# Router logits of the first token half from raw scores mixed by the condition blocks

### Which function is being tuned?

```python
w = weights[conditions]
h = einsum('bct,bcd->bdt', x, w)          # 1024 tokens of 256
logits = h @ gate_w.T                     # 64 logits per token
topv, topi = top_k(logits, 8)
W[token, topi] = softmax(topv)
gate, up = h @ gu_w per expert            # 64 each
out = sum over experts of (silu(gate) * up * W) @ dp_w
out = out + sigmoid(h @ sh_gate1_w.T) * shared_expert(h)
return x + out
```

### Which lines change?

The logits of a token are a sum over its 32 channels' raw scores x times router weights, mixed by the same condition matrix that makes h. For the first half, the kernel now computes the raw scores of the channels (`score_channels`, unsplit float32, from x transposed), copies them to `mixed`, and mixes them with `diag` in four matmuls (`logits_of_mixed`), which puts tokens on partitions at once; the high/low logit product, its copy and its transposes are left only for the second half. x transposed, which the last step also needs, is loaded in two halves, the first at the start of the kernel in place of x of the first half; both halves of x are requested behind the gather. The warm-up is 8 matmuls instead of 16. VectorE's first `router_shift` stands one step earlier.

```diff
--- before.py
+++ after.py
@@ -29,7 +29,7 @@
 QUARTERS = 4
 ROW = CHAN * COND // QUARTERS
 
-WARM_UP = 16
+WARM_UP = 8
 UNITS = 2 * PAIRS
 LAG = 3
 
@@ -87,6 +87,7 @@
 
 
         rw_raw = sb("rw_raw", [128, KC, LOGITS])
+        mixed = sb("mixed", [128, GROUPS // 2, LOGITS])
         rw_hi = sb("rw_hi", [128, KC, LOGITS], f32r)
         rw_lo = sb("rw_lo", [128, KC, LOGITS], f32r)
         top8 = sb("top8", [128, BLOCKS, TOP])
@@ -95,7 +96,7 @@
         denom = sb("denom", [128, 2, 8])
         recip = sb("recip", [128, 2, 8])
         route = sb("route", [128, BLOCKS, EXPERTS + 1])
-        logit_t = sb("logit_t", [LOGITS, TOKENS])
+        logit_t = sb("logit_t", [LOGITS, HALF])
         route_t = sb("route_t", [EXPERTS + 1, TOKENS])
         ident = sb("ident", [128, 128])
 
@@ -122,7 +123,9 @@
         itok_in = sem("itok_in")
         x_in = [sem(f"x_in{h}") for h in range(2)]
         rw_in = sem("rw_in")
-        xt_in = sem("xt_in")
+        xt_in = [sem(f"xt_in{h}") for h in range(2)]
+        mixed_ps_ready = sem("mixed_ps_ready")
+        mixed_ready = sem("mixed_ready")
         gu_in = [sem(f"gu_in{s}") for s in range(2)]
         dp_in = [sem(f"dp_in{s}") for s in range(2)]
         route_in = [sem(f"route_in{s}") for s in range(2)]
@@ -209,8 +212,13 @@
                 sp.dma_start(dp_raw[:, s, :], dp_w[bass.ds(p, 1), :, :].rearrange("a p n -> (a p) n")
                              ).then_inc(dp_in[s], 16)
 
+            def load_xt(half):
+                n = slice(half * HALF, (half + 1) * HALF)
+                sp.dma_start(xt_sb[:, :, n], x_t[:, n].rearrange("(k p) n -> p k n", p=128)).then_inc(xt_in[half], 16)
+
+            load_xt(0)
+            sp.wait_ge(gather_issued, 1)
             load_x(0)
-            sp.wait_ge(gather_issued, 1)
             load_x(1)
             load_gu(0, 0)
             load_gu(1, 1)
@@ -267,7 +275,7 @@
             refill_route(0, 0)
             refill_gu(0, 0)
             refill_dp(0, 0)
-            sp.dma_start(xt_sb[:, :, :], x_t.rearrange("(k p) n -> p k n", p=128)).then_inc(xt_in, 16)
+            load_xt(1)
             refill_route(0, 1)
             refill_gu(0, 1)
             refill_dp(0, 1)
@@ -336,6 +344,9 @@
             for half in range(2):
                 for j in range(2, 4):
                     place_block(act.copy, half, j).then_inc(diag_act_ready, 1)
+            act.wait_ge(mixed_ps_ready, 1)
+            act.activation(mixed[:, :, :], up_ps[:, 0, 0:4 * LOGITS].rearrange("p (b e) -> p b e", b=4), ACT.Copy
+                           ).then_inc(mixed_ready, 1)
 
             def split_gu(i, s, first):
 
@@ -373,10 +384,9 @@
                     act.activation(h_hi[:, k, half * HALF:(half + 1) * HALF], acc[:, 2 * k + half, :], ACT.Copy
                                    ).then_inc(h_hi_ready, 1)
 
-            def logit_t_copy(half):
-                act.wait_ge(logit_t_ps_ready, half + 1)
-                act.activation(logit_t[:, half * HALF:(half + 1) * HALF], acc[0:LOGITS, half, :], ACT.Copy
-                               ).then_inc(logit_t_ready, 1)
+            def logit_t_copy():
+                act.wait_ge(logit_t_ps_ready, 1)
+                act.activation(logit_t[:, :], acc[0:LOGITS, 1, :], ACT.Copy).then_inc(logit_t_ready, 1)
 
             def route_t_copy(half):
                 act.wait_ge(route_t_ps_ready, half + 1)
@@ -412,9 +422,8 @@
             split_gu(0, 0, True)
             h_split(1)
             split_gu(0, 1, True)
-            logit_t_copy(0)
             shared_split_gu()
-            logit_t_copy(1)
+            logit_t_copy()
             split_dp(0, 0, True)
             split_dp(0, 1, True)
             router_exp(0)
@@ -590,9 +599,9 @@
             h_split(0)
             split_gu(0, 0)
             h_split(1)
+            router_shift(0)
             split_gu(0, 1)
             shared_split_gu()
-            router_shift(0)
             split_dp(0, 0)
             split_dp(0, 1)
             router_normalise(0)
@@ -634,7 +643,8 @@
             for j in range(SLOTS - LAG, SLOTS):
                 inter_split(PAIRS // 2 - 1, j)
 
-            dve.wait_ge(xt_in, 16)
+            for half in range(2):
+                dve.wait_ge(xt_in[half], 16)
             for half, k, cols in PIECES:
                 dve.wait_ge(acc_done, 2 * half + k + 1)
                 in_bank = slice(cols.start - half * HALF, cols.stop - half * HALF)
@@ -662,21 +672,38 @@
                                        x_sb[:, gg, k * 128:k * 128 + 128], diag[:, gg, :], start=True, stop=True)
                     mm.then_inc(h_ps_ready, 1)
 
-            def logits(half):
+            def score_channels():
+
+                pe.wait_ge(rw_in, 16)
+                pe.wait_ge(xt_in[0], 16)
+                for b in range(4):
+                    for k in range(KC):
+                        mm = pe.matmul(up_ps[:, 0, b * LOGITS:(b + 1) * LOGITS], xt_sb[:, k, b * 128:b * 128 + 128],
+                                       rw_raw[:, k, :], start=k == 0, stop=k == KC - 1)
+                mm.then_inc(mixed_ps_ready, 1)
+
+            def logits_of_mixed():
+
+                pe.wait_ge(mixed_ready, 1)
+                pe.wait_ge(h_ready, 2)
+                for b in range(4):
+                    mm = pe.matmul(acc[:, 2, b * LOGITS:(b + 1) * LOGITS], diag[:, b, :], mixed[:, b, :],
+                                   start=True, stop=True)
+                mm.then_inc(logits_ready, 1)
+
+            def logits():
 
                 for k in range(KC):
-                    pe.wait_ge(h_ready, 2 * half + k + 1)
-                    n = slice(half * HALF, (half + 1) * HALF)
-                    mm = passes(acc[0:LOGITS, half, :], rw_hi[:, k, :], rw_lo[:, k, :], h_hi[:, k, n], h_lo[:, k, n],
-                                k == 0, k == KC - 1)
+                    pe.wait_ge(h_ready, 2 + k + 1)
+                    mm = passes(acc[0:LOGITS, 1, :], rw_hi[:, k, :], rw_lo[:, k, :], h_hi[:, k, HALF:TOKENS],
+                                h_lo[:, k, HALF:TOKENS], k == 0, k == KC - 1)
                 mm.then_inc(logit_t_ps_ready, 1)
 
-            def logits_transpose(half):
-
-                pe.wait_ge(logit_t_ready, half + 1)
+            def logits_transpose():
+
+                pe.wait_ge(logit_t_ready, 1)
                 for b in range(4):
-                    n = slice((4 * half + b) * 128, (4 * half + b + 1) * 128)
-                    mm = pe.transpose(acc[:, 2 + half, b * LOGITS:(b + 1) * LOGITS], logit_t[:, n],
+                    mm = pe.transpose(acc[:, 3, b * LOGITS:(b + 1) * LOGITS], logit_t[:, b * 128:b * 128 + 128],
                                       ident[0:LOGITS, 0:LOGITS])
                 mm.then_inc(logits_ready, 1)
 
@@ -762,15 +789,15 @@
             with pe.Fori(0, WARM_UP // 4) as _:
                 for _ in range(4):
                     pe.matmul(gate_ps[:, 0, 0:128], ident[:, :], ident[:, :], start=True, stop=True)
+            score_channels()
             condition(0)
             condition(1)
+            logits_of_mixed()
             pe.wait_ge(rw_ready, 1)
-            logits(0)
-            logits(1)
-            logits_transpose(0)
+            logits()
             pe.wait_ge(gu_ready, 1)
             product(0, 0, 0, gate_ps, gate_done)
-            logits_transpose(1)
+            logits_transpose()
             product(0, 0, 1, up_ps, up_done)
             gate_up(0, 1, True)
             route_transpose(0)
```

### Where does the old version spend its time?

The page is one execution under the profiler, slowest core; times in us unless marked ns, Lnnn a source line. Parts: engine busy times, 40 slices in busy tenths (PEclk is TensorE's granted clock), DMA queues, the critical chain, the costliest instruction groups (busy, mean ns, idle before and its releaser), DMA issues.

```text
span 286.6 us, 4459 instructions
## 1 busy us (share of the span) xinstructions
PE 281.0 (98%) x1264; PEld 232.6 (81%) x1264; DVE 185.5 (65%) x261; ACT 117.7 (41%) x219; POOL 109.6 (38%) x75
## 2 busy tenths in 40 slices
PE   7999999999999999999999999999999999999995
PEld 7878878788888888888888888888888888888883
DVE  1778588866676567665756576666656666566553
ACT  2768545243434442334334433343344334443340
POOL 2000496433443344334443444344433443344330
PEclk9999999999999999999999999999999999999999
DMA  4621598454442334444333444444243444433004
GB/s 113 219 81 59 165 301 221 122 128 128 120 105 89 100 100 126 128 128 128 95 106 77 115 118 128 128 128 109 84 111 93 115 128 128 128 91 89 3 0 146
DMA packets 17696, 33.55 MB, mean 117 GB/s; under 512 B 2746, under 2 KB 8378, under 8 KB 17692
## 3 DMA queue, kind: packets, MB, share of 16 engines
q1 hardware_dynamic: 17644, 33.37, 41.4%
q0 software_dynamic: 48, 0.13, 0.2%
HBM read 32.18 MB, written 1.31 MB: 117 GB/s over the span
## 4 chain that ended last, share of the span: by engine, by line
PE 91%; DMA 3%; ACT 2%; DVE 1%; issue 1%; POOL 0%; SPq 0%; DVEq 0%; POOLq 0%
PE acc L649 10%; PE acc L651 10%; PE acc L650 10%; PE gate_ps L651 10%; PE gate_ps L650 10%; PE gate_ps L649 10%; PE up_ps L651 10%; PE up_ps L650 10%; PE up_ps L649 9%; PE acc L661 1%; DMA gathered<-in_cond_w,table_row 1%; DMA route_bc<-routing_dram 1%; DMA itok_sb<-in_itok 1%; DMA routing_dram<-route_t 1%; DVE inter_lo L517 1%
## 5 line engine op out<-in xcount | busy, mean ns | idle before, releaser
L313 POOL TENSOR_TENSOR inter<-inter,route_bc 128x512 f32<-128x512 f32 x64 | 104.6, 1637 | 164.3 <-DVE inter L511 134.8
L511 DVE TENSOR_TENSOR inter<-silu_sb,up_ps 128x512 f32<-128x512 f32 x64 | 44.0, 688 | 72.4 <-PE up_ps L651 69.1
L359 ACT ACTIVATE silu_sb<-gate_ps 128x512 f32<-128x512 f32 x64 | 38.2, 598 | 99.8 <-PE gate_ps L651 99.8
L517 DVE TENSOR_TENSOR inter_lo<-inter,inter_hi 128x512 fp32r<-128x512 f32 x64 | 76.2, 1193 | 0.2 <-ACT inter_hi L366 0.2
L649 PE MATMUL acc<-inter_hi,dp_hi 128*128 128x512 f32 x128 | 50.0, 391 | 0.1
L649 PE MATMUL gate_ps<-h_hi,gu_hi 128*128 128x512 f32 x128 | 50.0, 391 | 0.0
L649 PE MATMUL up_ps<-h_hi,gu_hi 128*128 128x512 f32 x128 | 49.9, 390 | 0.0
L651 PE MATMUL acc<-inter_hi,dp_lo 128*128 128x512 f32 x128 | 49.8, 389 | 0.0
L650 PE MATMUL acc<-inter_lo,dp_hi 128*128 128x512 f32 x128 | 49.8, 389 | 0.0
L651 PE MATMUL gate_ps<-h_hi,gu_lo 128*128 128x512 f32 x128 | 49.8, 389 | 0.0
L650 PE MATMUL gate_ps<-h_lo,gu_hi 128*128 128x512 f32 x128 | 49.8, 389 | 0.0
(11 more groups left out here) (79 smaller groups left out, 200.9 us busy)
## 6 DMA issues: line engine op xcount, KB each, us to landing
route_bc<-routing_dram SPq DMA_DIRECT2D x60, 256.0 KB, 3.9
gu_raw<-in_gu_w SPq DMA_DIRECT2D x32, 256.0 KB, 3.4
dp_raw<-in_dp_w SPq DMA_DIRECT2D x32, 128.0 KB, 2.1
x_sb<-in_x SPq DMA_DIRECT2D x2, 512.0 KB, 3.8
route_bc<-routing_dram SPq DMA_DIRECT2D x8, 128.0 KB, 2.9
xt_sb<-in_x_t SPq DMA_DIRECT2D x1, 1024.0 KB, 7.7
out_t<-out_sb SPq DMA_DIRECT2D x3, 256.0 KB, 2.0
routing_dram<-route_t SPq DMA_DIRECT2D x2, 130.0 KB
```

The source lines that it names most:

```text
L313: pool.tensor_tensor(inter[:, j, :], inter[:, j, :], route_bc[:, s, half * HALF:(half + 1) * HALF], ALU.mult).then_inc(weighted, 1)
L359: act.activation(silu_sb[:, j % 2, :], gate_ps[:, j % 2, :], ACT.Silu).then_inc(silu_done, 1)
L511: dve.tensor_tensor(inter[:, j, :], silu_sb[:, j % 2, :], up_ps[:, j % 2, :], ALU.mult).then_inc(gated, 1)
L517: dve.tensor_tensor(inter_lo[:, j, :], inter[:, j, :], inter_hi[:, j, :].bitcast(f32), ALU.subtract).then_inc(inter_ready, 1)
```

### What were the times without the change?

| | before |
|---|---|
| time of the profiled execution | 288.17 us |
| span in the trace | 286.6 us |
| PE (TensorE matmul) busy | 281.0 us, 98% |
| PEld (weight load) busy | 232.6 us, 81% |
| DVE (VectorE) busy | 185.5 us, 65% |
| ACT (ScalarE) busy | 117.7 us, 41% |
| POOL (GpSimd) busy | 109.6 us, 38% |
| DMA, mean over the span | 117 GB/s |

### Did it help?

Run time went up by 0.65%.

The changed kernel took 290.35 us (median of 4 runs, 289.44 to 290.59) against 288.38 us before (4 runs, 288.12 to 288.67). The ratio is 1.0065, 95% interval [1.0051, 1.0079]; the medians lie 1.97 us apart. The traced execution was the fastest of the four, 289.44 us with a span of 287.6 us, against 288.17 and 286.6 us.

The account below looks back on a forecast made before the run. TensorE was taken as the bound, 281.0 of 286.6 us busy. Work 0.83 us less, against waits for late x (0.45 us) and the last h_lo, left about 0.25 us gain: 288.1 us, range 287.3 to 290.2 us.

Parts of the forecast that it names:

- the term for the condition matmuls: TensorE's 32 condition records ahead of the first expert product: begin about 0.45 us later than 8.66 us, at unchanged speed.
- the likeliest case: Whole kernel: TensorE keeps its speed in the condition matmuls, gain about 0.25 us; within 0.2% given chance 0.48.
- the strongest way to slower: Condition matmuls at the slow rate after half the warm-up and a pause: 2.7 us more, 290.7 us; one chance in four.
- The late x: First half's x requested at about 5.4 instead of 1.7 us, landing at 9.0 to 9.3 us; condition matmuls 0.45 us later.
- The work saved: TensorE ahead of the first expert product: logit matmuls and transposes leave, 0.8 us of mixing comes, net 0.83 us less.
- such a wait: Second-half logits need the last h_lo, ready at 14.5 instead of 13.90 us; first expert product near 15.25 us.
- the forecast of 0.25 us net: First expert product near 15.25 us instead of 15.49 us; gain about 0.25 us, hardly measurable.
- The chain behind it moves along: After the first expert product, routing weights, store and broadcast start from a TensorE position and shift with it.

Follow-up runs that it names:

- the second trace: The changed kernel run once more, unaltered, and traced in an execution of 290.17 us; measured 290.19 us, ratio 1.0066 against the kernel before.

### Why was the prediction wrong?

The forecast was 288.1 us, hardly a change; measured was 290.35 us, slower by 0.65%.

**The main cause is TensorE's clock.** The change halves the warm-up, matmuls of `ident` whose result is not used, and it ends at 5.34 us instead of 8.20 us. Then TensorE pauses for 0.50 us, works 1.97 us on the scores, and pauses for 0.97 us until x lands. The granted clock falls to 0.50, the lower of TensorE's two levels (1.2 instead of 2.4 GHz), near 8.5 us and is back near 11.9 us, and the condition matmuls, which everything waits for, take 5.32 us instead of 3.81 us. With 12 warm-up matmuls instead of 8 in the changed kernel and nothing else altered, the clock stayed at 1.00, the median condition record took 275 ns and all of them 3.97 us, and the kernel took 288.49 us instead of 290.19 us on the same chip. With 8 warm-up matmuls in the kernel before, and nothing else altered, these matmuls took 6.25 us and the kernel 291.10 us instead of 288.39 us. A warm-up that is shorter also leaves a longer pause behind it; which of the two lets the rate be low was not taken apart.

The step that failed is the term for the condition matmuls: the sum for the likeliest case left them at their old 3.81 us, and they took 5.32 us. Behind it stands the weighing of a risk that was seen. The prediction noted that a warm-up record (a float32 matmul is two records in the trace) took 0.203 us and a condition record 0.119 us, named a slow rate in the condition matmuls as the strongest way to slower with 290.7 us, and gave it or a part of it one chance in four. So the mechanism was named. Its price of 2.7 us was for all 32 records; 1.51 us of it were lost in the first trace of the changed kernel, 1.44 us in the second. That the named 290.7 us lies so near the measured 290.35 us is in part luck: the clock cost less than that price, while the saving was smaller than forecast and, in the second trace, x later. The chance was too low, since in both traces of the changed kernel it happened. A row that was at hand in the trace of the kernel before should have raised it (instructions of the warm-up line, duration ns min/median/max):

```profile
L764 PE MATMUL gate_ps<-ident x32: 274/421/553, 1.7 to 7.9; 128*128 128x128 f32 x32
```

A median of 421 ns says that about half or more of the old 32 records were slow; 275 ns is a fast one. The new warm-up is no longer than that half, so the clock could not be counted on to be up at its end and to last through two pauses. The Trainium skill, "TensorE: Matmul & The Clock Gate", "What's actually happening", has it that "the default state is throttled, and activity releases the throttle". The traces agree: the median warm-up record takes 421 or 422 ns in every kernel, and records of 275 ns come only at the end of a warm-up or behind it.

**The late x: right in kind, about right in size.** The prediction had the condition matmuls begin 0.45 us later, since x is requested later and lands 3.6 to 3.9 us after its request. In two traces of the changed kernel they began 0.12 and 0.69 us later. With the new loads alone in the kernel before they began 0.58 us later, and the kernel took 289.05 us instead of 288.39 us, ratio 1.0020 [1.0009, 1.0031].

**The work saved: partly.** The prediction had 1.63 us of logit matmuls and transposes leave and 0.8 us of mixing come. The eight mixing records took 0.84 us. But from the end of the condition matmuls to the first expert product it became 2.54 us instead of 3.02 us, 0.48 us less and not 0.83 us, since logits of the second half now wait for the low part of their h: VectorE had it at 14.92 us, the weights were loaded from 15.04 us (in the second trace 15.42 and 15.54 us, the same 0.12 us), TensorE paused for 0.13 us, and the first of these matmuls took 0.42 us instead of 0.23 us. That such a wait would eat part of the gain was said; the forecast of 0.25 us net needs the fast clock, and even with 12 warm-up matmuls it did not come: condition matmuls 0.63 us later and 0.16 us longer, the stretch behind them 0.60 us shorter, which is 0.2 us lost in that trace and a ratio of 1.0004 [0.9995, 1.0014].

**The chain behind it moves along: right.** In the first trace the first product was 1.15 us later, the matmul that waits for the routing weights 1.20 us, the span 1.0 us. That execution, 289.44 us, was the fastest of its run. The second trace, of 290.17 us, stands for the median: condition matmuls 0.69 us later and 1.44 us longer, the stretch behind them 0.48 us shorter, so the first product 1.65 us later, and the span, 288.4 us, 1.8 us longer.

Filling only the second pause, the one ahead of the condition matmuls, with four matmuls of `ident` did not make 8 warm-up matmuls safe: five of ten executions took 288.42 to 289.10 us, four about 291.7 us. With 4 warm-up matmuls and the same filling, a warm-up of 2.05 us and a pause of 2.01 us, the score matmuls took 3.65 us instead of 1.97 us and the kernel 291.12 us. So a warm-up that is too short leaves the score matmuls slow, and the traced execution with the filled pause is one in which the rate, once high, lasted. Whether the executions near 291.7 us were such slow starts was not traced and stays open. Nor were all executions of the changed kernel alike: of eight, four have the mean granted clock of 0.994 that goes with the fall that was traced, and four, at 290.18 to 290.95 us, have 0.997 to 1.000. What slowed those was not traced, but it too is gone with 12 warm-up matmuls, where all ten executions took 288.20 to 289.01 us.

### What carries over to other kernels?

Dummy matmuls ahead of the first real ones can set the speed of the critical path: before they are cut, look at the duration of one record in them and behind them, and at the pause that is left up to the first matmul that counts. Here, work moved into the warm-up (the score matmuls) did not take the place of the half that was cut, since it waited 0.50 us for its input and was followed by another wait; with 12 warm-up matmuls its input was there in time. Loading one tensor earlier made another later: half a microsecond on the first tensor needed was as much as the arithmetic saved.

### What did the runs show of the hardware?

- The clock fell in short pauses: in one trace behind a pause of 0.50 us and 1.97 us of fast work, near 8.5 us, within a pause of 0.97 us (in the second trace 0.43, 1.97 and 1.51 us, and the fall near 8.9 us). With the new loads alone a single pause of 1.48 us behind 6.07 us of unbroken work left the next records fast. The length of one pause did not tell by itself what became of the clock.
- A granted clock of 1.00 does not prove the high level at the start of a trace. In the kernel before with 8 warm-up matmuls these rows stand beside a median of 422 ns a record:

```profile
9.00:10.00 1.00, 1.00 (x6) 1.00 0.89 315
10.00:11.00 1.00, 1.00 (x7) 1.00 1.07 375
```

Six and seven records under way in a microsecond are the slow rate, where the kernel before has twelve. The number of records, or the duration of one, tells the level.
- One and the same program, with 8 warm-up matmuls and the second pause filled, took 288.4 us in some executions and 291.8 us in others; which of the two came was not set by the program.
- The rate did not rise at the same moment in every execution, though each warm-up began at 1.70 us. In the changed kernel the score records that began at 5.84 us were fast, 275 ns in the median. With 12 warm-up matmuls no warm-up record was, and the last began at 6.7 us:

```profile
L791 PE MATMUL gate_ps<-ident x24: 401/421/553, 1.7 to 6.7; 128*128 128x128 f32 x24
```
